# Attention in tiles of 128 tokens instead of 112, with five score buffers instead of four

## The edit

Keys are cut into 25 tiles of 128. 3136 is 24.5 times 128, so the last tile starts 64 tokens early and holds the last 128 tokens: its first 64 are also in the tile before. For these, the weights of g are zero and the sum of the exponentials leaves them out. The groups of four tiles become six of four and one of one. The scores and the exponentials rotate through five buffers instead of four; the accumulator T and the two matmul outputs M0 and M1 move up one bank, and M2 gives way to M0. The row of maxima is sent in six transfers per image instead of three. The diff, whole:

```diff
@@ -37,8 +37,11 @@
 BR = C // DM
 K, N, R = 4, 16, 4
 NT = C // P
-MT = 112
-NM = L // MT
+MT = P
+NM = (L + MT - 1) // MT
+NB = 5
+TWICE = NM * MT - L
+GROUPS = [(m, min(m + 4, NM)) for m in range(0, NM, 4)]
 UNITS = B * BR
 NJ = 4
 NK = N // NJ
@@ -66,6 +69,17 @@
 
 
 ORDER = [0, 2, 1, 3]
+
+
+def tile_at(m):
+
+    at = min(m * MT, L - MT)
+    return slice(at, at + MT)
+
+
+def own(m):
+
+    return slice(TWICE if m == NM - 1 else 0, MT)
 
 
 def done(rate, t, i=0):
@@ -335,7 +349,7 @@
             nh = sb("nh", [NM, 3, MT], BF16, scope=s)
             nr = sb("nr", [NM, 2, MT], scope=s)
             nrow = sb("nrow", [3, L], BF16, scope=s)
-            pex = sb("pex", [MT, 4, CH], scope=s)
+            pex = sb("pex", [MT, NB, CH], scope=s)
             acc = sb("acc", [MT, CH], scope=s)
             rden = sb("rden", [P, CH], scope=s)
             tr = sb("tr", [P, CH], scope=s)
@@ -348,7 +362,7 @@
             xh = sb("xh", [P, NT, CH], scope=s)
             xnp = sb("xnp", [P, NT, HP, WP], scope=s)
             pp = s.enter_context(nc.psum_tensor("pp", [P, 8, 512], F32))
-            T, M0, M1, M2 = (pp[:, i, 0:CH] for i in (4, 5, 6, 7))
+            T, M0, M1 = (pp[:, NB + i, 0:CH] for i in range(3))
             block = s.enter_context(nc.Block())
             scale = float(DI) ** -0.5
 
@@ -365,7 +379,8 @@
                     load_x((b + 1) % B)
                     sp.wait_ge(nm_sp, done(5, b, 4))
                     for i in range(3):
-                        sp.dma_start(nrow[i:i + 1, :], nh[:, i, :]).then_inc(a_nm, 16)
+                        sp.dma_start(nrow[i:i + 1, 0:L - TWICE], nh[0:NM - 1, i, :]).then_inc(a_nm, 16)
+                        sp.dma_start(nrow[i:i + 1, L - TWICE:L], nh[NM - 1:NM, i, own(NM - 1)]).then_inc(a_nm, 16)
                     with sp.Fori(0, NC) as c:
                         g = b * NC + c
                         sp.wait_ge(x1_s, done(1, g - 1))
@@ -380,17 +395,17 @@
             @block.tensor
             def _(pe):
                 def scores_t(b, c, m):
-                    pe.wait_ge(ex, done(NM, b * NC + c, m - 4))
-                    pe.matmul(pp[0:MT, m % 4, 0:CH], ph[:, m * MT:(m + 1) * MT], th[:, bass.ds(c * CH, CH)],
+                    pe.wait_ge(ex, done(NM, b * NC + c, m - NB))
+                    pe.matmul(pp[0:MT, m % NB, 0:CH], ph[:, tile_at(m)], th[:, bass.ds(c * CH, CH)],
                               start=True, stop=False)
-                    pe.matmul(pp[0:MT, m % 4, 0:CH], ones3[:], nrow[:, bass.ds(c * CH, CH)],
+                    pe.matmul(pp[0:MT, m % NB, 0:CH], ones3[:], nrow[:, bass.ds(c * CH, CH)],
                               start=False, stop=True).then_inc(st_mm, 1)
 
                 def weigh(g, m):
                     pe.wait_ge(ex, done(NM, g, m))
                     if m == 0:
                         pe.wait_ge(tr_s, done(1, g - 1))
-                    pe.matmul(T, gT[:, m, :], pex[:, m % 4, :], start=(m == 0), stop=(m == NM - 1))\
+                    pe.matmul(T, gT[:, m, :], pex[:, m % NB, :], start=(m == 0), stop=(m == NM - 1))\
                       .then_inc(av, 1)
 
                 def chain(g, step):
@@ -401,7 +416,7 @@
                         pe.wait_ge(t_s, done(1, g))
                         pe.wait_ge(ln_s, done(1, g - 1))
                         pe.matmul(M1, w_o[:, 0:P], tt[:], start=True, stop=True)
-                        pe.matmul(M2, w_o[:, P:C], tt[:], start=True, stop=True).then_inc(o_mm, 1)
+                        pe.matmul(M0, w_o[:, P:C], tt[:], start=True, stop=True).then_inc(o_mm, 1)
                     if step == 8:
                         pe.wait_ge(x1_s, done(1, g))
                         pe.matmul(M0, ones_c[:], x1[:, 0, :], start=True, stop=False)
@@ -436,13 +451,13 @@
                             mm = pe.matmul(pp[:, 1, 0:CH], w_thph[:, t, 1, :], xg[:, t, bass.ds(c * CH, CH)],
                                            start=(t == 0), stop=(t == NT - 1))
                         mm.then_inc(ph_mm, 1)
-                    for j in range(7):
+                    for j, (m0, m1) in enumerate(GROUPS):
                         pe.wait_ge(g_ev, done(7, b, j - 2))
-                        for i in range(4):
-                            m = 4 * j + i
+                        for m in range(m0, m1):
+                            i = m - m0
                             for t in range(NT):
                                 mm = pe.matmul(pp[0:MT, 2 + j % 2, i * P:(i + 1) * P],
-                                               xg[:, t, m * MT:(m + 1) * MT], w_thph[:, t, 2, :],
+                                               xg[:, t, tile_at(m)], w_thph[:, t, 2, :],
                                                start=(t == 0), stop=(t == NT - 1))
                         mm.then_inc(g_mm, 1)
 
@@ -455,13 +470,12 @@
                     passing(pe, "pe")
                     def scores(c, odd):
 
-                        for j in range(7):
+                        for j, (m0, m1) in enumerate(GROUPS):
                             bank = 4 * ((j + odd) % 2)
 
                             pe.wait_ge(s_max, done(7, b * NC + c, j - 2))
-                            for i in range(4):
-                                n = 4 * j + i
-                                mm = pe.matmul(pp[0:MT, bank + i, 0:CH], th[:, n * MT:(n + 1) * MT],
+                            for m in range(m0, m1):
+                                mm = pe.matmul(pp[0:MT, bank + m - m0, 0:CH], th[:, tile_at(m)],
                                                ph[:, bass.ds(c * CH, CH)], start=True, stop=True)
                             mm.then_inc(s_mm, 1)
 
@@ -472,7 +486,7 @@
                     pe.wait_ge(mx_red, done(1, b))
                     pe.matmul(pp[0:NM, 5, 0:MT], mxr[:], ident[0:MT, 0:MT], start=True, stop=True)\
                       .then_inc(mx_t, 1)
-                    pe.wait_ge(a_nm, 48 * b + 48)
+                    pe.wait_ge(a_nm, 96 * b + 96)
                     chunk(b, 0, False)
                     with pe.Fori(1, NC) as c:
                         chunk(b, c, True)
@@ -490,7 +504,7 @@
                         act.wait_ge(o_mm, done(1, g))
                         act.wait_ge(mean_mm, done(1, g - 1))
                         act.activation(x1[:, 0, :], M1, ACT.Identity, bias=bn_shift[:, 0:1], scale=bn_scale[:, 0:1])
-                        act.activation(x1[:, 1, :], M2, ACT.Identity, bias=bn_shift[:, 1:2], scale=bn_scale[:, 1:2])\
+                        act.activation(x1[:, 1, :], M0, ACT.Identity, bias=bn_shift[:, 1:2], scale=bn_scale[:, 1:2])\
                            .then_inc(y_s, 1)
                     if step == 10:
                         act.wait_ge(xc_s, done(1, g))
@@ -513,9 +527,9 @@
                     g = b * NC + c
                     for m in range(NM):
                         act.wait_ge(st_mm, done(NM, g, m))
-                        act.wait_ge(av, done(NM, g, m - 4))
-                        act.wait_ge(acc_s, done(NM, g, m - 4))
-                        act.activation(pex[:, m % 4, :], pp[0:MT, m % 4, 0:CH], ACT.Exp, scale=scale)\
+                        act.wait_ge(av, done(NM, g, m - NB))
+                        act.wait_ge(acc_s, done(NM, g, m - NB))
+                        act.activation(pex[:, m % NB, :], pp[0:MT, m % NB, 0:CH], ACT.Exp, scale=scale)\
                            .then_inc(ex, 1)
                         if chained:
                             chain(g - 1, c - 1, m)
@@ -527,10 +541,11 @@
                         passing(act, "act")
                         act.activation(th[:, bass.ds(c * CH, CH)], pp[:, 0, 0:CH], ACT.Identity,
                                        bias=col("theta_b")).then_inc(th_ev, 1)
-                    for j in range(7):
+                    for j, (m0, m1) in enumerate(GROUPS):
                         act.wait_ge(g_mm, done(7, b, j))
-                        act.copy(gT[:, 4 * j:4 * j + 4, :],
-                                 pp[0:MT, 2 + j % 2, :].rearrange("p (a n) -> p a n", a=4)).then_inc(g_ev, 1)
+                        at, a = own(m1 - 1), m1 - m0
+                        act.copy(gT[at, m0:m1, :], pp[at, 2 + j % 2, 0:a * P].rearrange("p (a n) -> p a n", a=a))\
+                           .then_inc(g_ev, 1)
 
                     act.wait_ge(a_store, 16 * b)
                     chunk(b, 0, False)
@@ -551,6 +566,7 @@
 
             @block.vector
             def _(dve):
+                dve.memset(gT[0:TWICE, NM - 1, :], 0.0)
                 dve.memset(xnp[:].rearrange("p t h w -> p (t h w)"), 0.0).then_inc(zeroed, 1)
 
                 def chain(g, step):
@@ -583,7 +599,8 @@
                             dve.tensor_copy(acc[:], pex[:, 0, :]).then_inc(acc_s, 1)
                         else:
                             dve.wait_ge(acc_s, done(NM, g, m - 1))
-                            dve.tensor_tensor(acc[:], acc[:], pex[:, m % 4, :], ALU.add).then_inc(acc_s, 1)
+                            at = own(m)
```

(9 more changed lines are left out.)

## The computation

```python
# layer 0: attention over all tokens, B, C, H, W = 8, 256, 56, 56, so 3136 tokens; DI = 128
theta = conv1x1(x, theta_w, theta_b).reshape(B, DI, N)
phi = conv1x1(x, phi_w, phi_b).reshape(B, DI, N)
g = conv1x1(x, g_w, g_b).reshape(B, DI, N)
scores = jnp.einsum('bdn,bdm->bnm', theta, phi) * DI ** (-0.5)
p = jax.nn.softmax(scores, axis=-1)
t = jnp.einsum('bdm,bnm->bdn', g, p).reshape(B, DI, H, W)
out = conv1x1(t, out_w, out_b)
inv = jax.lax.rsqrt(bn_var + BN_EPS)
out = (out - bn_mean[None, :, None, None]) * (bn_gamma * inv)[None, :, None, None] + bn_beta[None, :, None, None]
return out + x
# layer 1, unchanged code: layer norm, a selective scan in four directions over four
# groups of channels, layer norm, projection
```

## Baseline

| | before |
|---|---|
| time, median of 3 runs | 26127.91 us (26124.65 to 26133.35) |
| time of the profiled execution | 26118.37 us |
| span of the profiled execution | 26116.3 us |
| TensorE busy in the span | 22349.2 us (86%) |
| VectorE busy | 21933.1 us (84%) |
| ScalarE busy | 15581.3 us (60%) |
| GpSimd busy | 19839.2 us (76%) |
| TensorE busy, 1300 to 1950 us | 627.43 of 650 us |
| VectorE, ScalarE and GpSimd busy, 1300 to 1950 us | 271.48, 150.85 and 17.83 us |
| TensorE's granted clock, 1300 to 1950 us | 0.98 of full |
| the row of maxima is sent, first and last of the 8 images | from 218.0 to 4784.2 us |
| last score matmul of the attention stage starts | 5228.5 us |

### One profiled run, no edit

The page is one execution under the profiler, slowest core; times in us unless marked ns, Lnnn a source line. Parts: engine busy times, 40 slices in busy tenths (PEclk is TensorE's granted clock), DMA queues, the critical chain, the costliest instruction groups (busy, mean ns, idle before and its releaser), DMA issues. The chain is left out here.

```text
span 26116.3 us, 310023 instructions
## 1 busy us (share of the span) xinstructions
PE 22349.2 (86%) x68436; PEld 7812.9 (30%) x68436; DVE 21933.1 (84%) x14719; ACT 15581.3 (60%) x30555; POOL 19839.2 (76%) x10550
## 2 busy tenths in 40 slices
PE   9999999978888888888888888888888888888888
PEld 4444444422222222222222222222222222222223
DVE  4444444479999999999999999999999999999994
ACT  2222222266666666666666666666666666666665
POOL 0000000079999999999999999999999999999995
PEclk9999999988888888888888888888888888888888
DMA  0000000067777777777777777777777777777775
GB/s 17 15 15 15 15 15 15 15 132 151 150 150 150 151 152 150 151 151 151 150 150 150 151 151 150 150 150 150 151 150 150 150 151 151 150 151 150 151 150 136
DMA packets 2036558, 3202.18 MB, mean 123 GB/s; under 512 B 315096, under 2 KB 2025880, under 8 KB 2026016
## 3 DMA queue, kind: packets, MB, share of 16 engines
q1 hardware_dynamic: 2034720, 3182.87, 56.7%
HBM read 1402.39 MB, written 131.24 MB: 59 GB/s over the span
## 5 line engine op out<-in xcount | busy, mean ns | idle before, releaser
L1216 DVE TENSOR_TENSOR_SCAN hb<-ex,hb 128x898 f32<-128x898 f32 x7168 | 14263.9, 2013 | 356.8 <-ACT ex L981 356.7
L1147 POOL TENSOR_TENSOR prod<-hb,wb 128x896 f32<-128x896 f32 x7168 | 13694.9, 1928 | 790.7 <-DVE hb L1216 619.3
L981 ACT ACTIVATE ex<-wb,A 128x448 f32<-128x448 f32 x14340 | 8544.9, 629 | 4084.9 <-DVE hb L1216 4051.5
L1160 POOL TENSOR_TENSOR hb<-wb 128x896 f32<-128x896 f32 x2688 | 5611.1, 2087 | 0.0
L810 PE MATMUL y_ps<-prod,sum_n 128*32 128x448 f32 x28704 | 3791.0, 607 | 1611.5 <-POOL prod L1147 1610.5
L1226 DVE TENSOR_TENSOR hb<-wb,d_ps 128x1792 f32<-128x1792 f32 (+1 forms) x2689 | 4531.6, 1685 | 216.2 <-PE d_ps L801 216.2
L549 POOL TENSOR_TENSOR xh<-xc,rs 128x448 f32<-128x448 f32 x112 | 142.6, 1294 | 5109.3 <-ACT rs L502 5109.3
L801 PE MATMUL d_ps<-bcs,sel_b 32*128 32x448 f32 x5378 | 3234.2, 685 | 658.2 <-DVE hb L1226 656.9
L518 ACT ACTIVATE pex<-pp 112x448 f32<-112x448 f32 x1568 | 850.6, 542 | 3610.1 <-PE pp L386 3575.8
L586 DVE TENSOR_TENSOR acc<-acc,pex 112x448 f32<-112x448 f32 x1512 | 959.2, 634 | 2047.6 <-ACT pex L518 2037.6
L810 PEld LDWEIGHTS y_ps<-prod,sum_n 128*32 128x32 f32 x28704 | 600.1, 112 | 4096.7 <-POOL prod L1147 3214.6
(11 more groups left out here) (162 smaller groups left out, 23629.9 us busy)
## 6 DMA issues: line engine op xcount, KB each, us to landing
wb<-st SPq DMA_DIRECT2D x14368, 112.0 KB, 2.3
wb<-scratch_bc SPq DMA_DIRECT2D x3588, 336.0 KB, 6.1
scratch_bc<-bcs SPq DMA_DIRECT2D x898, 56.0 KB, 7.0
xc_pad<-scratch_xn SPq DMA_DIRECT2D x34, 841.0 KB, 10.4
xc_pad<-scratch_xn SPq DMA_DIRECT2D x34, 840.8 KB, 13.7
xg<-in_x SPq DMA_DIRECT2D x9, 3136.0 KB, 10.2
scratch_xn<-xnp SPq DMA_DIRECT2D x8, 3364.0 KB, 9.5
xs<-scratch_xn SPq DMA_DIRECT2D x231, 116.0 KB, 2.6
```

Of the source, the lines that this page charges most:

```text
L981: ins = act.activation(ex[:, s % 2, 512 * i + 63 * (1 - i):512 * i + 63 * (1 - i) + CH], wb[:, T.par(off), DL + g, :], ACT.Exp, scale=A[:, ...
L1147: pool.tensor_tensor(prod[:, s % 4, :, :], state(k)[:, g:g + 2, :], wb[:, T.par(), CN + k:CN + k + 1, :].to_broadcast([P, 2, CH]), ALU.mult)\
L1160: pool.tensor_tensor(state(k)[:, g:g + 2, :], wb[:, T.par(), DU + g:DU + g + 2, :], wb[:, T.par(), b:b + 1, :].to_broadcast([P, 2, CH]), A ...
L1216: dve.tensor_tensor_scan(o, a, o, 0.0, ALU.mult, ALU.add).then_inc(h_s, 1)
```

## A guess before measuring

TensorE was taken to bound the attention stage, the only part changed. Fewer tiles gain 477 us and 94 us are given back: 383 us less, so 25,745 us, between 25,690 and 25,840.

## On the chip

Run time went down by 1.7%.

The changed kernel takes 25,659.93 us (median of 4 runs, 25,649.49 to 25,663.3) where the kernel before takes 26,126.28 (median of 4, 26,071.57 to 26,133.35): 466 us less, a ratio of 0.9825 with a 95% interval of 0.9808 to 0.9842. The profiled executions took 26,118.37 and 25,662.41 us, 456 us apart.

What follows compares the result with a forecast made beforehand.

Steps and rivals of the forecast that it cites:

- The main cause of the gain: Attention stage: a 128 tile costs what a 112 one does but for its weight load; fewer tiles remove 477 us.
- the weight loads: Weighting pass: wider loads, only partly hidden, cost 15 ns on each of 1,400 tiles, 20 us (0 to 50).
- The stall at the chunk borders: Maxima pass: TensorE stalls 1.4 to 1.5 us at each of 6 chunk borders of 8 images, costing 70 us.
- The transfers: Storing the row of maxima: the doubled store adds perhaps 0.5 us per image, 4 us.
- 126 + 11 - 70 - 4: Outside the weighting pass: gains of 126 us (maxima tiles) and 11 (tiles of g), losses of 70 (stalls) and 4 (store).
- The fifth buffer: Attention stage: it lies off the path and brings nothing measurable.
- The way to slower: Maxima pass: border stalls cause half rate throughout, some 19 us per chunk, ending near 26,650 us; chance of slower 0.03.

## Review

### Why the prediction was right in direction and too small in size

The prediction: a tile of 128 tokens costs what one of 112 does but for its weight loads, so three tiles fewer are 477 us; 94 us are given back; 25,745 us (25,690 to 25,840). Measured: 25,659.93, 466 us less than before and 30 us below the range.

**The main cause of the gain, right.** TensorE sets the pace of the attention stage, and it has three tiles of 28 fewer in each chunk. With the 25 tiles of the changed kernel left at 112 tokens, which leaves 336 of the 3136 keys out, the kernel took 25,730.99 us, 393 us less than before. As forecast, 340 us of tiles went from the second pass, which computes the scores again and weighs g with them (168 at 2.024 us), and 126 us from the first pass, which finds the maxima (168 at 0.752 us).

**The step that failed: the weight loads.** I said that loads grow with the columns, 181 ns at 112 and 203 at 128, that the second pass hides them only in part, and put 15 ns on each of 1,400 tiles, 20 us. No row stood behind the 15 ns, and the 203 was the load of another matmul; the load of g in the second pass has 128 columns in both kernels and took 190 ns before and 189 after. The sign was wrong. I had read float32 loads and carried them to all matmuls of a tile. The float32 load of the score matmul did grow, to 193 ns, but that did not lengthen the tile: with the score matmul alone widened to 128 columns, the full-rate tile stayed at 2.024 us. The load that shows is the bfloat16 one of the bias matmul, which adds the negated maxima, and at 128 columns it takes 91 ns instead of 122. With the bias matmul widened as well, on the kernel before and with nothing else changed, the tile fell to 1.993 us and the kernel took 26,043.15 us against 26,124.29; some 45 of these 81 us are the shorter tile, the rest goes with fewer tiles at half rate. In the changed kernel a tile costs 1.991 us, so instead of costing 20 us the width gives 1,400 x 0.033 = 46: this term was off by 66 us. The Trainium skill, "TensorE: Matmul & The Clock Gate", section "Weight-path perf modes — Fast Weight Load (FWL) and DoubleRow", says that a faster load is on where there are 128 weight columns and the type isn't FP32. The traces agree on both: 122 to 91 ns for bfloat16 from 112 to 128 columns, and 181 to 193, no gain, for float32.

**A term that was left out: the time at half rate.** After the wait for the maxima at the start of each second pass TensorE runs at 1.2 GHz, and in the profiled execution of before it did so for 41 tiles (2 to 10 an image), after the change for 29 (3 or 4). Twelve tiles at 3.83 us instead of 2.02 are an estimated 22 us. Tile count, shorter load and this give 340 + 46 + 22 = 408; the traces show 406 between the first and the last bias matmuls of the second passes. Images with three such tiles in both traces show the first two terms alone: 431.1 us became 382.5 to 383.4, a gain of 382 to 389 us in eight images where 340 + 46 are 386. No run shows that the change itself lowers the count, nor what sets it: the kernel before with only its score matmul widened had 60 such tiles, with both widened 20, and each kernel was profiled once.

**The stall at the chunk borders, right in mechanism and too small.** After the lone last tile of a chunk, TensorE waits until VectorE has reduced the group of four before it. Forecast were 1.4 to 1.5 us at 48 borders, 70 us. The wait measured 1.56 us, 75 us in all, but from start to start a chunk of the first pass takes 20.61 us where its 25 tiles are 18.80, so a border costs 1.81 us and all of them 87. With the first pass in groups of 4, 4, 4, 4, 3, 3, 3 that wait vanished, the first pass of an image took 133.36 us instead of 142.66 (74 us in eight images), and the kernel took 25,574.34 us, 86 us less.

**The transfers, too small.** I gave the doubled store of the maxima 0.5 us an image. The six issues follow one another on one queue and take 4.3 us instead of about 2.5, and TensorE's wait grew from 5.3 to 6.9 us: 13 us for eight images, not 4.

**What adds up and what doesn't.** Outside the second pass 63 us were forecast (126 + 11 - 70 - 4) and 39 measured. The stalls account for 17 of the missing 24 and the transfers for 9, which is all of it within 2 us. Behind the attention stage the traces differ by 11 us in unchanged code, and the medians differ by 10 us more than the traces. Both are within what runs of one kernel do (26,071.57 to 26,133.35 before), and no cause was shown for them. So the 85 us between forecast and result are 66 of the loads and about 20 of the half rate, less 24 of stalls and transfers, and some 20 without a shown cause.

**The two claims of no effect.** The fifth buffer: with four, the changed kernel took 25,669.89 us, the difference of 10 us lies within the intervals, and the tile stayed at 1.991 us. The way to slower, a first pass thrown to half rate by the stalls, did not come: a group of four still took 3.01 us right behind a wait of 1.56 us, and the granted clock from 661 to 803 us, the first pass of one image with six such waits, was 1.00 of full.

### What to carry to other kernels

Where one engine streams fixed-length instructions over tiles, fewer and fuller tiles pay by count, in each stage that the tiles run through; check afterwards the ragged last group, since one short group at the end of each chunk cost 87 us here and evening out the groups took 74 of them back. Measure such a stall from start to start, not by the idle time alone. Price a weight load by type and width together and by whether it shows between its neighbours, not by the column count of another type: a bfloat16 operand of 112 columns widened to 128 was worth 45 to 50 us over 1,568 matmuls, while widening the float32 one changed no tile time. When timing changes of a few tens of us, count the tiles at half rate in both traces before giving the rest a cause.

### What the runs showed of the hardware that was not expected

A bfloat16 load of 3 rows took 121 to 123 ns at 112 columns and 90 to 91 at 128; the float32 loads of the score matmuls took 177 to 182 and 190 to 196. Among float32 matmuls only the bfloat16 difference showed in the tile's time.

The same wait of 5.25 to 5.3 us at the start of the second pass left TensorE at half rate for two tiles in some images and for up to ten in others: in the kernel before from 2830.08 to about 2836 us, and from its image at 2169.40 us on for ten tiles, the last 31 us later. The Trainium skill, "TensorE: Matmul & The Clock Gate", section "What's actually happening", says that the number of cold matmuls varies from run to run of one kernel. No run here shows that, since each kernel was profiled once; these traces show that the number varies from image to image in one run (2 to 10 tiles). A change from run to run would fit the two levels, 45 us apart, at which the kernel with 25 tiles of 112 ran; that link is argued, not shown.
